# A smaller first load, exchanged load queues, zero products from a broadcast constant, and new instruction orders in a fused adapter, attention and mixture kernel

## The edit

The two widest entries of `vecs` ("before" and "exp_b1") move to the last slice of `mats`, which leaves 48 columns, 192 bytes a row. SyncE's second load and ScalarE's first are exchanged. The zero products read a broadcast of a constant instead of the tile `idle`, whose memset goes. The lists of all four engines get new orders, and the number of zero products changes. (`shifted`, `exps_whole` and `SHIFTED` are added but never called.)

```diff
 VEC, NVEC = table(
...
-    ("hyp_b1", 1), ("hyp_b2", 1), ("sty_b1", 1), ("sty_g", 1), ("sty_b", 1), ("bv", 1), ("head4", HG),
-    ("before", E * E), ("exp_b1", E * FC))
+    ("hyp_b1", 1), ("hyp_b2", 1), ("sty_b1", 1), ("sty_g", 1), ("sty_b", 1), ("bv", 1), ("head4", HG))
...
-    ("Wo", D), ("sty_w1", SH // 2), ("hyp_w2", SH), ("W1", FF), ("W2", FF), ("router_w", E))
+    ("Wo", D), ("sty_w1", SH // 2), ("hyp_w2", SH), ("W1", FF), ("W2", FF), ("router_w", E),
+    ("before", E * E), ("exp_b1", E * FC))
...
-        idle = sb("idle", [128, 512], BF16)
+        zero = nc.const_aps.tensor(0.0, (128, 1), F32).bitcast(BF16)[:, 0:1]
...
             sp.dma_start(vec_sb[:, :], vecs).then_inc(s_vec, 16)
-            sp.dma_start(x_sb[:, :], xT).then_inc(s_x, 16)
+            sp.dma_start(mat_sb[:, 0:ADA_AT], mats[:, 0:ADA_AT]).then_inc(s_early, 16)
...
-                act.dma_start(mat_sb[:, 0:ADA_AT], mats[:, 0:ADA_AT]).then_inc(s_early, 16)
+                act.dma_start(x_sb[:, :], xT).then_inc(s_x, 16)
...
-                    pe.matmul(region, idle[:, 0:128], idle[:, 0:region.shape[-1]], start=True, stop=True)
+                    pe.matmul(region, zero.to_broadcast([128, 128]), zero.to_broadcast([128, region.shape[-1]]), start=True, stop=True)
```

GpSimd's list, then the parts of ScalarE's, TensorE's and VectorE's that move most:

```diff
             inverse_root(0, 0)
-            masked()
             inverse_root(1, 0)
             identity()
+            masked()
+            inverse_root(0, 1)
             biases()
-            inverse_root(0, 1)
+            inverse_root(1, 1)
             weights2_low(0)
             weights1_low(0)
-            inverse_root(1, 1)
...
+            weights2_low(3)
             weights1_low(3)
+            inverse_root(2, 0)
...
+            weights2_low(6)
+            inverse_root(3, 0)
+            weights1_low(6)
             style_scales()
...
             inverse_root(4, 0)
```

```diff
+            subject_out()
             queries(0, 0)
-            subject_out()
...
             exps(2)
+            style_values()
             turned_high(1)
-            style_values()
...
+            queries(1, 3)
             values(1)
+            exps(4)
+            context_turned(0)
             tables("exp_and_others")
-            queries(1, 3)
-            context_turned(0)
-            exps(4)
+            turned_high(4)
             exps(5)
-            turned_high(4)
```

```diff
-            pe.wait_ge(p_idle, 1)
-            filler(P[3][:, :], 11)
+            filler(P[3][:, :], 10)
             adapter_chosen()
             adapter_bias()
-            filler(P[3][:, :], 1)
...
             adapter_down(1)
-            filler(P[3][:, :], 11)
+            filler(P[3][:, :], 3)
+            adapter_turn(1)
+            adapter_out(1)
+            filler(P[3][:, :], 3)
+            subject()
             embedding_products()
-            adapter_turn(1)
+            filler(P[3][:, :], 1)
             turn_normed(0)
+            filler(P[3][:, :], 2)
             masks(0)
-            adapter_out(1)
-            subject()
-            filler(P[3][:, :], 1)
...
-            context(0)
-            project_k(1)
-            project_q(1)
-            project_v(1)
+            masks(6)
+            transposes(3)
             context(1)
```

```diff
-            dve.memset(idle[:, :], 0.0).then_inc(p_idle, 1)
...
+            valid_fours()
             angle(5)
-            valid_fours()
+            adapter_picked()
             angle(6)
+            angle(7)
+            chosen_expert()
             invalidity()
...
             keys(0)
             centred(1)
-            maxima(0)
-            maxima(1)
             scaled(1)
             stats(1, 1)
             moments(1, 1)
-            maxima(2)
-            turned_low(0)
+            maxima(0)
+            maxima(1)
             normed(1, 1)
             values_low(0)
+            maxima(2)
+            modulated(1)
+            turned_low(0)
             maxima(3)
```

More of the change, by code:

```diff
@@ L234, in build @@
         s_w = [sem(f"s_w{e}") for e in range(E)]
-        p_idle, p_ones, p_zero, p_zero_t, p_sty0, p_vones, p_half, p_eps, p_bf, p_mask, p_pick = [
-            sem(n) for n in ("p_idle", "p_ones", "p_zero", "p_zero_t", "p_sty0", "p_vones", "p_half", "p_eps", "p_bf", "p_mask", "p_pick")]
+        p_ones, p_zero, p_zero_t, p_sty0, p_vones, p_half, p_eps, p_bf, p_mask, p_pick = [
+            sem(n) for n in ("p_ones", "p_zero", "p_zero_t", "p_sty0", "p_vones", "p_half", "p_eps", "p_bf", "p_mask", "p_pick")]
         p_idf, p_a, p_t, p_idc, p_valid, p_oh4, p_hot_e, p_hots, p_invalid, p_hot_s, p_picked, p_passed = [
@@ L252, in build @@
         s_q, s_k, s_v, s_qT, s_kbd, s_vh, s_vl = [sem(n) for n in ("s_q", "s_k", "s_v", "s_qT", "s_kbd", "s_vh", "s_vl")]
-        s_score, s_max, s_exp, s_pt, s_hi, s_lo = [sem(n) for n in ("s_score", "s_max", "s_exp", "s_pt", "s_hi", "s_lo")]
+        s_score, s_max, s_shift, s_exp, s_pt, s_hi, s_lo = [sem(n) for n in ("s_score", "s_max", "s_shift", "s_exp", "s_pt", "s_hi", "s_lo")]
         s_cx, s_rsum, s_ctxv, s_tc, s_ctxT, s_z2 = [sem(n) for n in ("s_cx", "s_rsum", "s_ctxv", "s_tc", "s_ctxT", "s_z2")]
@@ L266, in build @@
         LOW_ON_DVE = (1, 3, 5, 7, 9, 11, 13, 15)
+        SHIFTED = ()
         def up_to(n, mine):
@@ L356, in inverse_root, with shifted @@
                 pool.tensor_tensor(rstd[:, n, b:b + 1], spread, neghalf[:, :], ALU.pow).then_inc(s_rs[n], 1)
+            def shifted(s):
+                b, g = divmod(s, GROUPS)
+                heads = slice(g * HG, (g + 1) * HG)
+                pool.wait_ge(s_max, s * 2 + 2)
+                pool.tensor_tensor(negs[:, b, heads, :], negs[:, b, heads, :], negmax[:, b, heads].unsqueeze(2).to_broadcast([128, HG, S]),
+                                   ALU.subtract).then_inc(s_shift, 1)
             def weights1_low(e):
@@ L387, in _ @@
             weights2_low(2)
+            weights2_low(3)
             weights1_low(3)
-            style_scales()
[L390 to L398, removed]
+            inverse_root(2, 0)
+            weights1_low(4)
+            weights2_low(4)
+            weights1_low(5)
+            weights2_low(5)
+            weights2_low(6)
+            inverse_root(3, 0)
+            weights1_low(6)
+            style_scales()
             inverse_root(4, 0)
+            weights1_low(7)
             weights2_low(7)
-            weights1_low(7)
             inverse_root(2, 1)
@@ L494, in exps, with exps_whole @@
                     ins.then_inc(s_exp, 1)
+            def exps_whole(s):
+                b, g = divmod(s, GROUPS)
+                heads = slice(g * HG, (g + 1) * HG)
+                act.wait_ge(s_shift, up_to(s, SHIFTED))
+                act.activation(probs[:, b, heads, :].rearrange("p h s -> p (h s)"), negs[:, b, heads, :].rearrange("p h s -> p (h s)"),
+                               ACT.Exp, scale=-1.0).then_inc(s_exp, 2)
             def turned_high(s):
@@ L527, in hidden @@
                 e, slot = n % E, n % SLOTS
+                if n == 0:
+                    act.wait_ge(s_late, 16)
                 act.wait_ge(s_eu, n + 1)
@@ L532, in hidden @@
                     col = slice(c * S, (c + 1) * S)
-                    ins = act.activation(hide[:, slot, col], up_bank(n)[:, col], ACT.Relu, bias=vec("exp_b1", e * FC + c, 1))
+                    ins = act.activation(hide[:, slot, col], up_bank(n)[:, col], ACT.Relu, bias=mat("exp_b1", e * FC + c, 1))
                 ins.then_inc(s_ev, 1)
@@ L595, in _ @@
             hidden(7)
+            hidden(8)
             route_exp(1)
-            hidden(8)
             hidden(9)
@@ L826, in expert_up_high @@
                 pe.wait_ge(s_max, STEPS * 2)
-                pe.matmul(bank[:, :], idle[:, 0:128], idle[:, :], start=True, stop=False)
+                pe.matmul(bank[:, :], zero.to_broadcast([128, 128]), zero.to_broadcast([128, 512]), start=True, stop=False)
                 pe.wait_ge(s_hT, b + 1)
@@ L927, in _ @@
             style_second()
+            masks(3)
             scores(2)
-            masks(3)
             transposes(0)
+            masks(4)
+            turn_normed(1)
             style_third()
+            scores(3)
             transposes(1)
-            scores(3)
             style_products()
-            turn_normed(1)
-            masks(4)
+            project_k(1)
+            context(0)
+            project_v(1)
+            masks(5)
+            project_q(1)
             transposes(2)
-            context(0)
-            project_k(1)
-            project_q(1)
-            project_v(1)
+            masks(6)
+            transposes(3)
             context(1)
-            masks(5)
-            transposes(3)
-            masks(6)
             scores(4)
@@ L953, in _ @@
             attended(0)
+            transposes(4)
             scores(6)
-            transposes(4)
             scores(7)
@@ L963, in _ @@
             pe.wait_ge(s_max, STEPS * 2)
-            filler(P[0][:, :], 2)
+            filler(P[0][:, :], 1)
             ff_down(0, 0)
```

(116 more changed lines are left out.)

## The program it belongs to

```python
x = rotate(x, theta, phi)                          # pairs of columns turned by angles
# adapter: 128 -> 32 -> (expert chosen by id, 32x32) -> 128, residual, layer norm
h = gelu(x @ down_W.T + down_b); h = h @ Wsel.T + bsel (if the id is valid) + domain_emb
x = ln(h @ up_W.T + up_b + x) * gamma + beta
# block: modulation by a time embedding, 16 heads of 8, bias and mask, then a feed-forward
scale, shift = silu(sin_emb(timestep)) @ W_ada + b_ada
x = ln(x) * (1 + scale) + shift
p = softmax(where(mask, -inf, q @ k.T / sqrt(8) + attention_bias))
x = x + (p @ v) @ Wo + bo
x = x + gelu2((ln(x) * g2 + beta2) @ W1 + b1) @ W2 + b2
# mixture: layer norm, norm over tokens, gain and shift by subject, top 2 of 8 experts (128 -> 512 -> 128)
y = sum_e gate_e * (relu(h @ w1_e + b1_e) @ w2_e + b2_e)
out = x + y
```

## The kernel as it stood

| | before |
|---|---|
| median of 3 runs | 71.31 us |
| the profiled execution | 71.38 us |
| its span, slowest of 8 cores | 69.6 us (68.4 to 69.6) |
| granted TensorE clock, all cores | 1.0 |
| TensorE (PE) busy | 64.2 us, 92% |
| VectorE (DVE) busy | 49.7 us, 71% |
| ScalarE (ACT) busy | 46.1 us, 66% |
| GpSimd (POOL) busy | 38.5 us, 55% |
| HBM read | 8.23 MB |

### Profiler output for the unedited kernel

The page is one execution under the profiler, slowest core; times in us unless marked ns, Lnnn a source line. Parts: engine busy times, 40 slices in busy tenths (PEclk is TensorE's granted clock), DMA queues, the critical chain, the costliest instruction groups (busy, mean ns, idle before and its releaser), DMA issues.

```text
span 69.6 us, 2081 instructions; the slowest of 8 cores (68.4 to 69.6 us)
## 1 busy us (share of the span) xinstructions
PE 64.2 (92%) x700; PEld 49.9 (72%) x700; DVE 49.7 (71%) x223; ACT 46.1 (66%) x142; POOL 38.5 (55%) x60
## 2 busy tenths in 40 slices
PE   3998999899999899699999999999999999999960
PEld 1334963775568855547896599889799999899950
DVE  5249588893999698559789978466689949508840
ACT  0606238837999979999991227899359899369100
POOL 6200007988999973069979997016835185613200
DMA  0889999999999999800000000000000000100001
GB/s 0 190 173 227 260 307 311 306 348 306 349 314 307 316 339 360 323 12 0 9 0 5 0 0 0 0 9 0 0 14 0 0 0 0 47 0 0 0 0 38
DMA packets 3081, 8.47 MB, mean 122 GB/s; under 512 B 480, under 2 KB 1456, under 8 KB 2816
## 3 DMA queue, kind: packets, MB, share of 16 engines
q1 hardware_dynamic: 2832, 8.02, 37.2%
q10 hardware_dynamic: 240, 0.34, 2.1%
HBM read 8.23 MB, written 0.13 MB: 120 GB/s over the span
## 4 chain that ended last, share of the span: by engine, by line
PE 62%; DVE 13%; ACT 11%; DMA 5%; issue 5%; ACTq 0%; DVEq 0%
PE bank L725 5%; PE bank L895 5%; DMA vec_sb<-in_vecs 5%; PE bank L897 5%; PE bank L896 5%; PE bank L865 5%; PE bank L864 5%; PE bank L866 5%; ACT probs L493 3%; DVE negs L1243 3%; PE bank L612 3%; PE bank L629 2%; DVE pT_low L1252 2%; ACT L422 2%; PE bank L891 2%
## 5 line engine op out<-in xcount | busy, mean ns | idle before, releaser
L533 ACT ACTIVATE hide<-bank,vec_sb 128x128 f32<-128x128 f32 x64 | 17.3, 398 | 5.1 <-PE bank L866 3.7
L372 POOL TENSOR_TENSOR hide_low<-hide 128x512 bf16<-128x512 f32 x8 | 9.3, 1162 | 10.4 <-ACT hide L533 10.4
L612 PE MATMUL bank<-idle 128*128 128x512 bf16 x34 | 11.3, 460 | 1.2 <-DVE idle L1027 1.2
L356 POOL TENSOR_TENSOR rstd<-mv,neghalf 128x1 f32<-128x1 f32 x8 | 4.8, 600 | 12.9 <-DVE mv L1200 12.8
L895 PE MATMUL bank<-w_sb,hide 128*128 128x128 bf16 x64 | 11.7, 219 | 0.0
L897 PE MATMUL bank<-w_sb,hide_low 128*128 128x128 bf16 x64 | 11.7, 219 | 0.0
L896 PE MATMUL bank<-w_low,hide 128*128 128x128 bf16 x64 | 11.6, 217 | 0.0
L865 PE MATMUL bank<-hT,w_low 128*128 128x128 bf16 x60 | 10.7, 218 | 0.0
L864 PE MATMUL bank<-hT,w_sb 128*128 128x128 bf16 x60 | 10.7, 218 | 0.0
L866 PE MATMUL bank<-hT_low,w_sb 128*128 128x128 bf16 x60 | 10.7, 217 | 0.0
L493 ACT ACTIVATE probs<-negs,negmax 128x128 f32<-128x128 f32 x32 | 10.1, 394 | 0.3 <-DVE negmax L1243 0.3
(11 more groups left out here) (207 smaller groups left out, 159.1 us busy)
## 6 DMA issues: line engine op xcount, KB each, us to landing
w_sb<-in_experts SPq DMA_DIRECT2D x8, 512.0 KB, 17.1
bias_sb<-in_bias SPq DMA_DIRECT2D x2, 1024.0 KB, 11.2
mat_sb<-in_mats SPq DMA_DIRECT2D x1, 516.0 KB, 16.2
mat_sb<-in_mats SPq DMA_DIRECT2D x1, 256.0 KB, 5.4
mat_sb<-in_mats ACTq DMA_DIRECT2D x1, 240.0 KB, 3.9
sml_sb<-in_smls SPq DMA_DIRECT2D x1, 203.1 KB, 6.5
mat_sb<-in_mats SPq DMA_DIRECT2D x1, 192.0 KB, 6.0
mat_sb<-in_mats SPq DMA_DIRECT2D x1, 160.0 KB, 6.3
```

The lines of the kernel that those rows point to most:

```text
L372: pool.tensor_tensor(hide_low[:, slot, :], hide[:, slot, :], high(hide[:, slot, :]), ALU.subtract).then_inc(s_hl_pool, 1)
L533: ins = act.activation(hide[:, slot, col], up_bank(n)[:, col], ACT.Relu, bias=vec("exp_b1", e * FC + c, 1))
L612: pe.matmul(region, idle[:, 0:128], idle[:, 0:region.shape[-1]], start=True, stop=True)
```

## Measured

Change in run time: +5.1%.

The change makes the kernel slower: 74.97 us (median of 4 runs, 74.49 to 75.82) against 71.32 us, a ratio of 1.051 with a 95% interval of 1.047 to 1.055. Some executions fall into a slower state; each ratio here compares the other executions alone, while the medians are those of all, so the two can differ a little. The profiled execution took 75.03 us, its slowest core 73.0 us against 69.6 us.

What follows compares the result with a forecast made beforehand. TensorE was taken as full from about 41 us to the last expert product, so only earlier stages could gain: 71.31 - 0.25 (start) - 0.4 (orders) = 70.66 us, stated as 70.7 us, range 70.0 to 71.5 us.

Steps and rivals of the forecast that it cites:

- the landing of the matrices: Start of the kernel: the 240 KB of matrices, second on the busier queue, let `picked` start at 5.4 to 5.5 us.
- a gain of 0.2 to 0.3 us: Start of the kernel: `picked` starts at 5.4 to 5.5 us instead of 5.70 us, gaining 0.2 to 0.3 us.
- the zero products' earlier start: TensorE at the start: the zero constant starts the fillers some 0.4 us sooner, which nothing needs.
- The orders: Attention: GpSimd's root for batch 1 precedes the biases, work falls into DVE's wait; 0.4 of 0.7 us counted, other orders nothing.
- The small first load: Start: first load shrinks from 72 to 24 KB, so DVE's vector chain starts earlier, perhaps at 3.8 us.
- The expert stage: From about 41 us TensorE has no room, 25.7 us busy in 26 us; the change can only bring it forward.
- The cost of a zero product: TensorE at the start: fillers reading the zero constant cost no more per product than before.
- The way to a slower end: Matrices land at about 6.0 us, `picked`, angles, sine and Gelu table load slip; about 71.8 us; slower had chance 0.15.

## Afterwards

### Why the prediction was wrong

**The main cause.** The first matrices, 240 KB, were moved from the front of ScalarE's queue to the second place of SyncE's. On the slowest core they landed 5.6 us after issue instead of 3.9 us, and `picked`, the adapter's first multiplication by them, waited until 6.79 us instead of 5.70 us. TensorE had run out of zero products and stood idle for 2.17 us, and its products came at the lower clock level (421 ns instead of 275 ns each, at a granted clock recorded as 1.00): from the first product to the first layer norm's statistics the adapter took 5.11 us instead of 3.48 us. The exchange alone in the kernel before made it 4.5% slower (74.68 us), and taking it back alone in the changed kernel brought 74.97 us down to 72.63 us. So 2.3 to 3.3 us of the 3.65 us are the exchange, and about 0.7 us the new orders.

**The step that failed first: the landing of the matrices.** The prediction saw that the matrices stand second in the queue and that `picked` waits for them, but put the start of `picked` at 5.4 to 5.5 us, beside x's 4.6 us for 128 KB in that place; it came at 6.79 us. It counted a gain of 0.2 to 0.3 us where 1.09 us were lost. 240 KB in the place of 128 KB had to be later than x, which had itself landed near 5.8 us: its own row would have given at least 5.8 us. Beside it, the DMA rows before showed only 103 GB/s between 4 and 5 us; after, it is 59 GB/s, and on the slowest core of both kernels what stands second in a queue landed behind that hole. The Trainium skill's page "DMA: Bandwidth & Descriptors", section "Queues, rings and completion order", says that each DMA engine alternates between the queues packet by packet and takes a queue's descriptors in order. The trace agrees for the order: on the slowest core, before and after, the second load of each queue lands at 5.8 us or later, behind the first. Cores differ in this: on three of the eight cores of the kernel before x landed at about 4.7 us, and on three of the changed one the matrices at 5.6 to 5.7 us. Only the slowest core counts.

**The step that was missing: the clock.** The sum had no term for the clock level; the prediction said of the zero products' earlier start that nothing needs it. They were what kept TensorE occupied until the matrices came: 11 of them ended at 6.05 us, 0.22 us ahead of the adapter's product; 10 that start 0.4 us sooner end at 5.18 us. With 15 of them in the changed kernel, matrices still late, the adapter was back at 3.19 to 3.27 us on all cores, and the kernel at 73.94 us. This term is 1.63 us on the slowest core, more than the wait itself. What sets the level is only in part known: with the loads put back and one step of maxima moved, one core had its products at the lower level right behind the 10 zero products, with no pause, and took the same 5.11 us.

**The orders: right about the piece, wrong about the chain.** The prediction took a gain of 0.4 us from moving batch 1's norm forward, as GpSimd's root for it now precedes the biases. With the loads put back, attention's input of batch 1 (x2T) does come 7.3 us behind that of batch 0 instead of 8.8 us. But this norm needs two roots of GpSimd, and the second still stands behind the biases. TensorE's new list puts the transpose of that norm ahead of batch 0's second transposes, which moved from 18.38 to 20.26 us. Counted from x2T of batch 0, the experts' input of batch 0 (hT) came 0.4 us later and the end 0.7 us later. The chain of waits with the loads put back runs from the biases (17.46 us) through the root (17.94 us) and the norm (18.54 us) into this transpose (19.00 us); with VectorE's third maxima ahead of the norm, the transpose and hT both came 0.55 us later. So the norm and its transpose are on the chain; that their place in TensorE's list makes the whole 0.4 us is argued, since no run moved the transpose alone. Of the other 0.3 us, behind hT of batch 0, no run isolates the cause.

**What held.** The small first load makes VectorE's short chain start earlier (2.9 instead of 4.4 us on the slowest core) and is worth nothing: with it alone the kernel took 71.18 us. The expert stage is full and only shifts. The cost of a zero product is the same from a constant as from a tile, 0.43 us apart at the lower level. The way to a slower end was named (the matrices late, at 71.8 us), but with 6.0 us for the landing and without the clock it had too small a size. When the exchange alone let them land at 6.0 us on the slowest core, the kernel took 74.68 us.

### What to carry to other kernels

When a load changes its place in a queue, take its landing from the row of what stood in that place, on the slowest core, and add for the bytes that it has more; put a load that everything waits for first in a queue. Zero products are part of the schedule: when they start sooner or the first real product comes later, measure their number anew, by the durations of the real products on every core. Bringing one batch's step forward on the engine that both share can be paid by the other batch, so ask for each moved step what it makes wait if its own input is late.

### What the runs showed of the hardware that was not expected

- The time from attention's input (x2T) to the experts' input (hT) of batch 0 was the same to 0.02 us on all eight cores of the kernel before (25.90 to 25.92 us), while x2T itself differed by 1.2 us. What varies between cores is the start: the landing of the first loads and the clock level of the first products.
- With early matrices and 10 zero products the clock level was a matter of the core: in the changed kernel with the two loads put back the adapter took 3.23 us on one core and 3.95 us on another, with `picked` at 4.25 and 4.26 us. In the changed kernel with 15 zero products no core differed by more than 0.1 us.
- The granted clock read 1.00 at the start of the kernel before and of the changed one, although the zero products were spaced 0.43 us apart there and 0.22 us later on. There the durations told the level, and the record didn't.
- The length of a pause didn't tell the level: after 1.60 us a core with 10 zero products fell to the lower one (3.89 us for the adapter), after 1.61 us a core with 15 kept the upper one (3.27 us), and with no pause at all a core with 10 stayed at the lower one until about 12.5 us (5.11 us).
